# Transformer layer for 16 sequences: the order of chunks and gate products, and which engine makes masks, query spread and result sum

**Trace summary.** One profiled execution on the slowest core, in us unless ns is written; L12 is line 12 of the kernel. 1 busy time (PEld: TensorE's weight loads), 2 busy tenths in 40 slices (PEclk: granted clock), 3 DMA queues, 4 the chain that ended last, 5 costly groups with the idle time before them and its releaser, 6 DMA issues.

```text
span 438.5 us, 18766 instructions
## 1 busy us (share of the span) xinstructions
PE 405.5 (92%) x7827; PEld 355.0 (81%) x7827; DVE 362.6 (83%) x966; ACT 263.3 (60%) x554; POOL 171.8 (39%) x306
## 2 busy tenths in 40 slices
PE   8898888999999999999999999999999999999856
PEld 3797777897979898897979798888979797988625
DVE  4888475898998888888988988888989979988775
ACT  7555566384848577484848586684848484656221
POOL 4669334270616253351717153442607160311010
PEclk9999998999999999999999999999999999999988
DMA  8311929358492919376584929284765739100000
GB/s 264 119 27 47 254 47 261 58 183 161 143 202 95 223 50 258 66 226 120 171 173 142 201 71 232 53 241 97 220 124 187 147 107 209 31 4 14 7 8 25
DMA packets 84276, 57.76 MB, mean 132 GB/s; under 512 B 7776, under 2 KB 76256, under 8 KB 84064
## 3 DMA queue, kind: packets, MB, share of 16 engines
q1 hardware_dynamic: 82848, 56.51, 50.9%
q10 hardware_dynamic: 1344, 0.06, 0.3%
HBM read 31.31 MB, written 24.77 MB: 128 GB/s over the span
## 4 chain that ended last, share of the span: by engine, by line
PE 57%; DVE 30%; issue 7%; ACT 4%; POOL 1%; DMA 1%; DVEq 0%; POOLq 0%; ACTq 0%
PE MX L558 10%; DVE MXR L1698 10%; PE SC L558 8%; PE MX L564 6%; PE SC L564 6%; DVE XM L1848 5%; DVE MK L1836 4%; PE BA L536 3%; PE BA L537 3%; PE BA L538 3%; ACT PT L1102 2%; DVE OT L1656 2%; PE BB L536 2%; DVE MH L1712 2%; PE BB L538 2%
## 5 line engine op out<-in xcount | busy, mean ns | idle before, releaser
L1698 DVE TRANSPOSE_TENSOR_REDUCE MXR<-MX 128x16 f32<-128x512 f32 x256 | 176.6, 704 | 38.4 <-PE MX L564 33.6
L1102 ACT ACTIVATE PT<-SC 128x512 f32<-128x512 f32 x248 | 142.0, 601 | 36.8 <-PE SC L564 34.0
L558 PE MATMUL MX<-Z,K 128*128 128x128 f16 (+1 forms) x1056 | 103.0, 218 | 7.8 <-DVE MXR L1698 3.4
L558 PE MATMUL SC<-Z,K 128*128 128x128 f16 x992 | 96.5, 218 | 1.7 <-ACT PT L1102 1.3
L558 PEld LDWEIGHTS MX<-Z,K 128*128 128x128 f16 x1056 | 65.1, 98 | 16.5 <-DVE MXR L1698 11.4
L564 PE MATMUL MX<-R,TZ 128*128 128x64 f16 x1354 | 69.7, 192 | 0.0
L558 PEld LDWEIGHTS SC<-Z,K 128*128 128x128 f16 x992 | 62.5, 98 | 6.1 <-ACT PT L1102 4.5
L564 PE MATMUL SC<-R,TZ 128*128 128x64 f16 x1270 | 65.5, 192 | 0.0
L2034 POOL TENSOR_SCALAR OC<-OC 128x256 f16<-128x256 f32 x14 | 5.7, 408 | 135.4 <-DVE OC L1681 135.4
L564 PEld LDWEIGHTS MX<-R,TZ 128*128 128x128 f16 x1354 | 56.8, 97 | 0.0
L564 PEld LDWEIGHTS SC<-R,TZ 128*128 128x128 f16 x1270 | 53.5, 98 | 0.0
(11 more groups left out here) (277 smaller groups left out, 872.1 us busy)
## 6 DMA issues: line engine op xcount, KB each, us to landing
turned_q<-QA SPq DMA_DIRECT2D x28, 512.0 KB, 4.4
R<-turned_q SPq DMA_DIRECT2D x56, 256.0 KB, 5.6
K<-wide_k SPq DMA_DIRECT2D x14, 384.0 KB, 6.5
flat_q<-QK SPq DMA_DIRECT2D x28, 128.0 KB, 2.0
Z<-flat_q SPq DMA_DIRECT2D x56, 64.0 KB, 3.7
wide_k<-QK SPq DMA_DIRECT2D x14, 192.0 KB, 2.0
XF<-in_x SPq DMA_DIRECT2D x16, 128.0 KB, 4.4
XB<-in_x SPq DMA_DIRECT2D x16, 128.0 KB, 4.3
```

What stands on the lines that cost most here:

```text
L558: last = mm(o[:, :, split:QR], keys_of, moving[:, :, split:QR], start=g == 0 and not split, stop=g == NG - 1 and not groups, skip_group_ch ...
L1102: copy(PT[:, rt, :, QR * lb:QR * lb + QR], score_bank(bt, n)[:, :].rearrange("p (h l) -> p h l", h=NH), ACT.Exp, scale=SCALE).then_inc(s_e ...
L1698: v.tensor_reduce(MXR[:, rt, :].rearrange("p (j g b) -> p g j b", j=4, b=8)[:, :, :, lb], MX[n % 2][:, :].rearrange("p (h l) -> p h l", l= ...
```

**Timings so far.**

| | before |
|---|---|
| time, median of 3 (lowest to highest) | 440.52 us (439.08 to 441.63) |
| the profiled execution: its own time / span | 440.31 us / 438.5 us |
| busy: TensorE, VectorE, ScalarE, GpSimd | 405.5, 362.6, 263.3, 171.8 us |
| chain of waits by engine | TensorE 57%, VectorE 30%, issue 7%, ScalarE 4% |
| one step, 197.90 to 222.17 us: length | 24.27 us |
| in it busy: TensorE, VectorE, ScalarE, GpSimd | 23.56, 21.14, 15.86, 10.26 us |
| granted clock of TensorE in that step; last 38.5 us | 1.00; 0.91 |

**Task.**

```python
x = x + attn(layernorm(x))
#   attn: softmax((q.k + q.pos_emb[clip(r - l, -64, 8) + 64]) * scale) @ v @ Wo.T + bo
#   x (16, 256, 128), 16 heads of 8 channels
x = x + ffn(layernorm(x))
#   ffn: logits = x @ gate_w.T; sel = argmax(logits); rw = sigmoid(max(logits))
out = zeros_like(x)
for e in range(8):
    xs = x * (rw * (sel == e))[:, None]
    out = out + (xs @ w_up[e].T) * silu(xs @ w_gate[e].T) @ w_down[e].T
```

**Patch.** In a step, TensorE does the value projection of i1 (now into bank MX[0]) ahead of PV, and the first maximum chunk ahead of the second gate product; the turn of x goes between the last two score chunks, and the down product is split around a maximum chunk. VectorE makes the first pair of XM directly after the masks MK, ahead of both OT turns; the MH masks are no longer compares of VectorE but two copies of MK by ScalarE. The layer norm statistics of i3 move to the head of the step. The final sum is made by a ScalarE copy out of PSUM and a GpSimd add. GpSimd, not ScalarE, spreads the queries, right behind its QK split. VS has three buffers. The prologue gets matching moves. The core of the diff:

```diff
-        VS = [sb(f"VS{p}", [P, NT, NH, QR], F32) for p in range(2)]
+        VS = [sb(f"VS{p}", [P, NT, NH, QR], F32) for p in range(3)]
         def v_bank(bt):
-            return BC if bt.b < 2 else PO
+            return BC if bt.b < 2 else PO if bt.b == 2 else MX[0]
@@ TensorE, max_chunk, values, step_all @@
                 if n == 0:
+                    if bt.b > 2:
+                        pe.wait_ge(s_v, bt.count(1, 1))
...
-                elif bt.b > 1:
+                elif bt.b == 2:
                     pe.wait_ge(s_ot, bt.by(-2).count(2, 1))
+                elif bt.b > 2:
+                    pe.wait_ge(s_tr, bt.by(-1).count(NCH, NCH - 1))
...
                 score_chunk(m1, 14)
+                x_turn(i2)
                 score_chunk(m1, 15)
-                x_turn(i2)
+                values(i1)
                 experts(m2)
                 max_turn(i0)
                 pv(m1, 0)
                 pv(m1, 1)
-                values(i1)
                 gate_up(m2, 0)
                 project_qk(i2)
+                max_chunk(i1, 0)
                 gate_up(m2, 1)
-                max_chunk(i1, 0)
                 max_chunk(i1, 1)
                 score_chunk(i0, 0)
...
                 score_chunk(i0, 8)
-                down(m2)
+                down_half(m2, 0)
                 max_chunk(i1, 9)
+                down_half(m2, 1)
                 x2_turn(m1)
@@ ScalarE @@
+            def hidden_masks(bt):
+
+                if not bt.there():
+                    return
+                act.wait_ge(s_mk, bt.count(NE, NE))
+                if (due := bt.by(-1).count(2, 2)) is not None:
+                    act.wait_ge(s_hm, due)
+                for a in range(2):
+                    rows = slice(NI * a, NI * a + NI)
+                    copy(MH[rows, :, :], MK[rows, :, :].rearrange("p (e a) l -> p a e l", a=2)[:, a],
+                         ACT.Copy).then_inc(s_mh, 2)
...
+            def result(bt):
+
+                if not bt.there():
+                    return
+                act.wait_ge(s_dn_full, bt.count(1, 1))
+                prev = Batch(bt.trip, bt.off - 2)
+                if (due := prev.half(16, 16)) is not None:
+                    act.wait_ge(s_y[prev.par], due)
+                copy(Y[bt.par][:, :, :], BB[:, 0:NT * D].rearrange("p (t d) -> p t d", t=NT),
+                     ACT.Copy).then_inc(s_yc, 1)
...
                 load_m(i0)
                 values(i1)
+                hidden_masks(m2)
                 qk(i2)
                 gates_scale(m2)
                 gate_tanh(m2)
...
                 exps(i0, 5)
-                spread_queries(i2)
                 exps(i0, 6)
                 norm2(m1)
                 exps(i0, 7)
                 exps(i0, 8)
                 turned_x2(m1)
+                result(m2)
                 exps(i0, 9)
@@ VectorE, step_all @@
             def step_all(trip, u):
                 i3, i1, i0, m1, m2 = [Batch(trip, u + k) for k in (3, 1, 0, -1, -2)]
+                ln1_stats(i3)
                 max_cut(i0)
                 max_scale(i0)
+                ln1_aggregate(i3)
                 masks(m2)
-                hidden_masks(m2)
+                rows_mask(m2, 0)
                 out_turn(m1, 0)
-                rows_mask(m2, 0)
                 out_turn(m1, 1)
                 rows_mask(m2, 1)
                 out_norm(m1)
                 out_scale(m1)
                 out_back(m1)
                 maxima(i1, 0)
+                maxima(i1, 1)
                 hidden_gate(m2)
                 hidden_product(m2)
-                maxima(i1, 1)
                 maxima(i1, 2)
                 attended(m1)
                 maxima(i1, 3)
...
                 maxima(i1, 4)
                 ln2_aggregate(m1)
                 maxima(i1, 5)
-                ln1_stats(i3)
+                hidden_mask_first(m2)
                 maxima(i1, 6)
-                hidden_mask(m2)
-                ln1_aggregate(i3)
+                hidden_mask_second(m2)
                 maxima(i1, 7)
                 maxima(i1, 8)
                 maxima(i1, 9)
-                result(m2)
                 maxima(i1, 10)
@@ GpSimd @@
+            def result(bt):
+
+                if not bt.there():
+                    return
+                pool.wait_ge(s_yc, bt.count(1, 1))
+                apart(pool, bt)
+                g.tensor_tensor(Y[bt.par][:, :, :], Y[bt.par][:, :, :], X2[bt.par][:, :, :],
+                                ALU.add).then_inc(s_yf, 1)
...
+            def spread_queries(bt):
+
+                if not bt.there():
+                    return
+                pool.wait_ge(s_qad[1 - bt.par], bt.by(-3).half(32, 32))
+                for s in range(2):
+                    pool.wait_ge(s_qk16, bt.count(2, s + 1))
+                    g.tensor_scalar(QA[:, s, :, 0:L].rearrange("p a (x z) -> p a x z", z=4)[:, :, :, 0],
+                                    QK16[:, s, 0:L].rearrange("p (x a) -> p a x", a=4), 1.0, 0.0,
+                                    ALU.mult, ALU.add).then_inc(s_qa, 1)
...
                 attention(m1)
                 hidden(m2)
                 qk(i2)
+                spread_queries(i2)
                 rstd2(m1)
                 rows2(m1)
                 rstd1(i3)
                 rows1(i3)
+                result(m2)
                 residual(i0)
```

More of the change, by code:

```diff
@@ L293, in build @@
         s_yf = sem("s_yf")
+        s_yc = sem("s_yc")
         s_table = sem("s_table")
@@ L461, in write_queries @@
                     sp.wait_ge(s_r[bt.par], due)
-                sp.wait_ge(s_qa, bt.by(-2).count(1, 1))
+                sp.wait_ge(s_qa, bt.by(-2).count(2, 2))
                 for r in (0, 2):
@@ L468, in step_all @@
             def step_all(trip, u):
-                cur, nxt3 = Batch(trip, u), Batch(trip, u + 3)
+                cur, nxt4 = Batch(trip, u), Batch(trip, u + 4)
                 load_m(cur, (2, 3))
@@ L473, in step_all @@
                     store(late)
-                if nxt3.there():
-                    load_xf(nxt3)
+                if nxt4.there():
+                    load_xf(nxt4)
                 if cur.there():
@@ L508, in _ @@
             write_queries(x3)
+            load_xf(Batch(0, 5))
             load_keys(x3)
@@ L679, in pv @@
                 if half == 0:
-                    if bt.by(1).there() and bt.b > 0:
+                    if bt.b == 1:
                         pe.wait_ge(s_v, bt.by(1).count(1, 1))
-                    elif ends(bt):
+                    elif bt.b > 1:
                         pe.wait_ge(s_ot, bt.by(-1).count(2, 1))
@@ L695, in pv @@
                             h = 4 * (2 * half + gg) + j
-                            last = mm(pv_bank(bt, half)[32 * j:32 * j + 32, L * gg:L * gg + L], VS[bt.par][:, rt, h, :],
+                            last = mm(pv_bank(bt, half)[32 * j:32 * j + 32, L * gg:L * gg + L], VS[bt.b % 3][:, rt, h, :],
                                       PT[:, rt, h, :], start=rt == 0, stop=rt == NT - 1,
@@ L799, in down, with down_half @@
                 down_tile(bt, 1).then_inc(s_dn_full, 1)
+            def down_half(bt, t):
+                if not bt.there():
+                    return
+                if t == 0:
+                    pe.wait_ge(s_hm, bt.count(2, 2))
+                last = down_tile(bt, t)
+                if t == 1:
+                    last.then_inc(s_dn_full, 1)
             def down_last(t):
@@ L844, in logits @@
                 elif (due := bt.by(-1).count(1, 1)) is not None and not ends(bt):
-                    pe.wait_ge(s_yf, due)
+                    pe.wait_ge(s_yc, due)
                 for t in range(NT):
@@ L1024, in _ @@
             max_chunk(x2, 2)
+            project_out(x0)
             score_chunk(x1, 2)
@@ L1029, in _ @@
             max_chunk(x2, 4)
-            project_out(x0)
-            for n in range(4, 9):
+            for n in range(4, 10):
                 score_chunk(x1, n)
@@ L1034, in _ @@
             x2_turn(x0)
-            for n in range(9, 11):
-                score_chunk(x1, n)
-                max_chunk(x2, n + 1)
+            score_chunk(x1, 10)
+            max_chunk(x2, 11)
+            score_chunk(x1, 11)
             logits(x0)
-            score_chunk(x1, 11)
             max_chunk(x2, 12)
@@ L1134, in queries, with spread_queries @@
                      ACT.Copy).then_inc(s_qd, 1)
-            def spread_queries(bt):
+            def spread_queries(bt, s):
                 if not bt.there():
@@ L1141, in spread_queries @@
                     act.wait_ge(s_qzero, 2)
-                else:
+                elif s == 0:
                     act.wait_ge(s_qad[1 - bt.par], bt.by(-3).half(32, 32))
-                act.wait_ge(s_qk16, bt.count(2, 2))
-                copy(QA[:, :, :, 0:L].rearrange("p s a (x z) -> p s a x z", z=4)[:, :, :, :, 0],
-                     QK16[:, :, 0:L].rearrange("p s (x a) -> p s a x", a=4), ACT.Copy).then_inc(s_qa, 1)
```

(52 more changed lines are left out.)

**Predicted.** It took TensorE as nearly the bound, with only its pauses to win: 0.65 us at the head and 0.7 us in the middle of a step, 0.85 of these 1.35 us counted on, 13 x 0.85 = 11 us; 429.5 us, range 423 to 438.

**Effect.** Run time went up by 3.3%.

The changed kernel takes 456.66 us (median of 4 runs, 454.14 to 456.78), the kernel before 441.07 us (median of 4). The ratio is 1.033, with a 95% interval of 1.030 to 1.037. So it is 3.3% slower, where 2.5% faster had been forecast.

What follows compares the result with a forecast made beforehand.

Steps and rivals of the forecast that it cites:

- The step that failed: Over a step, ScalarE and GpSimd were to take the moved work in idle time; no size of its own given.
- TensorE is nearly the bound: In each of thirteen like steps of 24.27 us TensorE is busy 23.56 us; only its pauses can be won.
- the 0.85 us counted on: Gain a step that the prediction counted on, out of 1.35 us of TensorE's waits at the head and in the middle.
- XM sooner and the value projection moved: Head of a step: XM about 1.3 us sooner, projection ahead of PV, first gate product about 0.65 us sooner.
- VectorE's shorter work clears the waits for MXR in the middle: Middle of a step: with about 1.3 us less for VectorE, most short TensorE waits go, some 0.7 us in all.
- the expected 11 us: Whole-kernel gain forecast: 13 steps times 0.85 us.
- The other side: Early chunk: if R's loads slip 1.2 us, a step takes 24.6 us, the kernel 445 us; slower given 0.10.

**Why the prediction was wrong.**

All eight kernels can be laid out on two stretches of a step, from the start of PV (the attention products) to TensorE's turn, that is transpose, of X2N (the second norm's output), and from there to the next PV. On the way lies H, GpSimd's split of the expert product; it is followed there by the split of QK (queries and keys), then by the statistics of the second norm, from which ScalarE and GpSimd make X2N. Each number is a difference of two starts in a TensorE timeline, H from GpSimd's, in one step near 200 us. "Chunk" is the first maximum chunk, which the change puts ahead of the second gate product; R are its relative-position terms, loaded from DRAM.

| kernel | time, us | step | PV to H | PV to X2N turn | turn to PV |
|---|---|---|---|---|---|
| before | 441.07 | 24.27 | 9.69 | 17.49 | 6.78 |
| before, spread on GpSimd | 456.31 | 25.46 | 9.69 | 18.68 | 6.78 |
| after | 456.66 | 25.52 | 9.37 | 18.41 | 7.11 |
| after, chunk behind the gate product | 460.3 | 25.87 | 9.72 | 18.77 | 7.10 |
| after, spread behind the norm statistics | 451.5 | 24.70 | 9.79 | 17.60 | 7.10 |
| after, spread on ScalarE, step with a wait for R | 445.08 | 24.95 | 10.30 | 17.85 | 7.10 |
| the same run, step without it | 445.08 | 24.02 | 9.36 | 16.92 | 7.10 |
| the same, chunk back | 442.34 | 24.37 | 9.72 | 17.26 | 7.11 |
| the same, and the gate product GS first on VectorE | 439.03 | 24.04 | 9.12 | 16.95 | 7.09 |

In the kernel with the spread behind the norm statistics and in the one with it on ScalarE, steps differ, as the chunk waits for R in some of them: ten steps on end take 25.01 and 24.41 us in the mean. In the others they agree within 0.03 us.

**The main cause.** The change puts the spread of the queries into GpSimd's order between the QK split and the statistics of the second norm. That delays X2N, and with it TensorE's turn and ScalarE's exponentials, in every step. The kernel before with this move alone took 456.3 us, 3.6% over the 440.65 us of the unchanged kernel run beside it; the changed kernel with the spread back on ScalarE took 445.1 us instead of 456.7 us. In the trace the move lengthens GpSimd's way from H to the norm statistics by 1.61 us a step, where about 0.2 us of slack stood ahead of the X2N turn. By the table the way from H to the turn grew from 7.80 to 9.04 us, and the rest of the ring, from the turn to the next H, stayed at 16.47 and 16.48 us: in this kernel the move is the whole loss, and the rest of the change gave and cost nothing. In full, from PV to the turn: H 0.32 us sooner, the statistics 1.61 us later, from there to X2N 0.17 us less, slack 0.20 us less, together 0.92 us; the stretch behind the turn adds 0.33 us; 13 x 1.25 = 16.3 us, against 15.6 us measured.

**The step that failed.** The prediction said that ScalarE and GpSimd take the moved work in idle time. GpSimd was idle for 58% of a step (10.26 us busy of 24.27 us), but not in this place: from H on it worked through H, QK and the norm statistics VE, RS and NM without a pause, and ScalarE made X2F, from which X2N comes, as soon as NM was there (NM's end 213.11 us, X2F's start 213.15 us). That is a question of order, and the busy share could not answer it. With the same spread one place later, behind these statistics, the waits for X2N fell from 19.0 to 4.2 us in all.

**TensorE is nearly the bound.** The prediction said so and that only TensorE's pauses can be won. It is busy for 23.56 of 24.27 us, so the pauses were 0.71 us a step, less than the 0.85 us counted on. And a ring through all four engines was only 0.2 us shorter than the step: PV, gate products, GS and HF (the expert product on VectorE), GpSimd's splits, X2F, X2N, its turn, exponentials, PV. The prediction looked at the pauses of TensorE and not at the slack of that ring. In the kernel before GpSimd was done with X2N at 215.24 us and the turn started at 215.53 us, 0.29 us later; in the changed kernel, where the turn waits, 0.09 us remain of that. The prediction did not compare the two.

**XM sooner and the value projection moved: 0.65 us sooner at the first gate product.** The start came as foreseen: PV to the first gate product took 4.32 us before and 3.59 us after. It gave nothing in the end. Only 0.32 of the 0.73 us reach H, since VectorE makes GS behind two maxima instead of one; with GS first again, and the chunk back and the spread on ScalarE, H came 0.57 us sooner than before. And PV itself starts 0.33 us later behind the X2N turn. The prediction put the value projection into TensorE's wait for the last exponentials, but that wait was 0.17 us before, and the projection takes 0.33 us there (231.01 to 231.34 us).

**VectorE's shorter work clears the waits for MXR in the middle, 0.7 us.** Wrong. TensorE's waits for MXR, the row maxima, came to 3.4 us in 10 places in the whole run before, not 13 x 0.7 = 9.1 us, and to 8.3 us in 19 places after. VectorE's busy time in a step is as good as unchanged (21.14 and 21.17 us), though the masks MH (0.87 us) and the result sum Y (0.39 us) left it: its two products HM went from 0.68 us each to 0.79 and 0.94 us, and LIX, a small operation of the gate's argmax (128 x 16), from 0.13 to 0.57 us. And TensorE waited for X2N in the middle, whatever VectorE did. With the spread on ScalarE, the chunk back and GS put first, the kernel took 439.03 us beside 441.78 us for the kernel before: 2.75 us of the expected 11 us.

**The other side: R in time for the early chunk.** The prediction said that R lands 3.5 us ahead of the chunk's old place, taking 4.6 us to landing for the last issue, and that the early chunk wants it 2.7 us sooner. But 4.6 us is the first load's; the last takes 6.7 us and leaves 1.5 us (221.8 + 6.7 = 228.5 against 230.0), and the early chunk starts 2.06 us sooner behind PV (7.66 us before, 5.60 us after). So at an unchanged step the chunk would come about 0.6 us too soon. In the changed kernel itself the chunk does not wait, since X2N makes the step long. With the spread on ScalarE it waited in some steps, for 0.75 us in the one looked at and 6.6 us in all (1.5 us in the kernel before), and moving the chunk back took the ratio to the kernel before from 1.010 to 1.004. With the spread on GpSimd, where R is in time, moving it back cost 0.8% (460.3 against 456.66 us). So this rival was real, but it was not the one that set the measured time.

**What stays open.** Behind the X2N turn every kernel with the change takes 7.1 us to the next PV, and both without it 6.78 us. Two things of the change lie in that stretch: ScalarE copies Y, the expert output (0.38 us), between X2T, the turned X2N, and an exponential, and TensorE does the value projection (0.33 us) ahead of PV. These 0.33 us a step, 4 us in all, are part of the reason that even the fastest of the kernels tried is only 0.6% under the kernel before; TensorE's timelines point to the projection (its 0.33 us; the work ahead of it in this stretch took 0.11 us more, from 6.10 to 6.21 us, and what follows it 0.11 us less, from 0.68 to 0.57 us), but neither was tried alone. The layer norm statistics, the masks on ScalarE and the split down product were not tried alone either.

**What to carry to other kernels.**

An idle share says nothing about a place in an engine's order: before work is moved to an engine, find what stands behind the place and who waits for it, and read that reader's slack as the time between the producer's end and the reader's start. A reader without a wait had 0.2 us left here. For the landing of a group of loads take the last of them, which took longest here (6.7 us, the first 4.6 us), and ask again after another wait has gone, since a shorter step brings the loads' deadline forward.

**What the runs showed of the hardware.**

- GpSimd's spread of 256 f16 elements per partition, written and read with a step of four elements, took 0.77 to 0.79 us in the kernel with the spread one place later (median 0.776 us; in the step looked at, VectorE ran only two maxima out of PSUM beside it), and up to 1.22 us in the kernel after (median 0.99 us). ScalarE took about the same for it (0.81 us median). A GpSimd copy of 256 contiguous elements from f32 to f16 took 0.41 us.
- The two engines stretched each other. VectorE's HM product took 0.678 us in the kernel before and 0.79 and 0.94 us in one step of the kernel after, where it overlaps the spread (GpSimd's spread 219.07 to 220.9 us, HM at 218.86 and 220.21 us). The Trainium skill, SBUF — State Buffer, section "SBUF: two separate sides", states that the pair of ports which VectorE and GpSimd share is locked by one of them for a whole instruction when VectorE reads two SBUF inputs and GpSimd reads SBUF. HM reads HT and MH, both in SBUF, and this trace agrees as far as it goes: both were held up by a few tenths of a us (0.94 - 0.68 = 0.26 us, and 1.22 - 0.77 = 0.45 us). The stretching of the spread was not the cause of the loss: with the spread alone added to the kernel before, one of its instructions took 0.786 us in the median, at most 0.792 us, and the loss was as large.
- VectorE's LIX, 128 x 16 elements, took 0.133 us in the median in the kernel before and 0.569 us in the kernel after, where it runs beside a GpSimd addition of 128 x 256 elements (LIX 229.50 to 230.07 us, the addition XBB 229.31 to 230.03 us). Before, it ran behind that addition (219.94 us against an end at 219.80 us).
- A ScalarE copy over only 64 partitions was no cheaper for it: each half of MH, 64 x 1024 elements, took 1.05 us, and the copy X2T of 128 x 512, as many elements, 0.60 us. Both halves took 2.1 us, against 0.87 us for the four compares on VectorE.
